# Attention on one core: the product with the values is issued one unit later, in two halves of 256 queries, with four buffers of exponentials

## The chip, the cores and the metric

The kernel runs on one core of a Trainium2 chip, in one launch. The metric is the device time of the whole launch in microseconds (us). Engines are named as in the profile: PE is TensorE, PEld its weight loads, DVE is VectorE, ACT is ScalarE, POOL is GpSimd, SP is SyncE, which issues most DMAs.

## The reference, cut to what matters

The input x is 4 x 1024 x 256 floats. It is layer-normalised to xn; the output is x plus an attention of xn plus a mixture of experts of xn. The change lies in the attention:

```
q = rope(split(xn @ Wq + bq)); k = rope(split(xn @ Wk + bk)); v = split(xn @ Wv + bv)   # 4 batches x 16 heads x 1024 x 16
scores  = einsum('bhnd,bhmd->bhnm', q, k) / sqrt(256)
weights = softmax(scores, axis=-1)
inter   = einsum('bhnm,bhmd->bhnd', weights, v)      # then joined over the heads, @ Wo + bo
```

The mixture of experts (8 experts, the best 1024 tokens of each, hidden size 1024) shares nothing with the change but the routing, which is finished on the side during the attention's first group.

## The kernel before, in words

Three blocks follow each other: `norm_stage` (normalise, project, rotate, start the routing), `attention_stage`, and `output_stage` (output projection, experts). The change touches `attention_stage` only.

The 64 pairs of batch and head are worked in 16 **groups** of 4 heads (HG = 4). A group has 16 **units** (UNITS): unit u takes half u // 8 of the queries (512 of them) and tile u % 8 of the keys (128 of them), for all four heads. So a unit holds four **tiles**, numbered 4u to 4u+3, one for each head, each of 128 keys by 512 queries.

Each query's maximum has to be known before its exponentials. So every group is worked twice on PE. First `scores` (L982) makes 32 score tiles of 128 queries by 1024 keys, each as two matmuls of 512 columns, and `take_max` (L1145) on DVE reduces each to a maximum. Then `scores_t` (L969) makes the transposed tile with two more rows of contraction that hold the negated maximum, `ACT.Exp` (L1127) on ACT turns it into exponentials in SBUF (buffer `pt`), and `outputs` (L997) multiplies these with the values. `scores` runs 12 units ahead of the group's own units and is spread over the units of the group in front, two score tiles (four matmuls) to a unit.

The matmuls of L969 and L982 contract over 50 and 48 rows, and each head's operands lie in the upper or the lower 64 partitions, so a matmul of L969 and one of L982 from different partition halves can run side by side. The product of L997 contracts over all 128 rows and gives 17 columns (16 values and the sum of the exponentials) for each of four heads, at PSUM partitions 0, 32, 64 and 96. In float32 each of these four products is two matmul records in the trace, so a unit has eight: four of a first pass, four of a second.

**PSUM.** Four banks hold score tiles, two slots of two banks (SB). Three banks (TB) hold transposed tiles in rotation: tile n needs the bank of tile n-3, so its exponential must be done (`bank_free`, L842 to L856). One bank (OB = 7) collects the products.

**The order of the work** is written out by hand for each engine, with semaphores. On PE, `group` (L1046 to L1088) goes through the units; block u issues the transposed tiles of unit u+1 (`next(ahead)`, four times), the four score matmuls (`step(0)` to `step(3)`), and `outputs` of unit u:

```
tile 0; tile 1; step 0; tile 2; step 1; outputs(u); tile 3; step 2; step 3
```

Here "tile 0" stands for the first transposed tile of unit u+1, and so on. `step 0` waits until DVE has reduced the score tile two before (`max_done`), `outputs` until all four exponentials of its unit are done (`exp_done`).

**On ACT** (`group`, L1116 to L1131) a unit is four exponentials. `pt` has two buffers, so unit u waits for `pv_done` of unit u-2. At the end of each half (8 units) the finished products are copied out of bank 7 by `copy_outputs` (L1110 to L1114). The copy waits for the last product of the half; the first product of the next half waits for the copy (`o_copied`, L994). The copy stands behind the third exponential of units 0 and 8.

**Blocks 4 and 12** (TURN_B, TURN_A) hold extra work: `turn_outputs` (L1001 to L1009) transposes a copied half back with four PE transposes into a score slot, `normalise` (L1165, L1169) on DVE divides by the sums, `split_max` (L1155, L1157) on DVE prepares the negated maxima, `turn_max` (L1015) transposes them on PE, and ACT and SP put them into the rows of the query operand (L1108, L876), which the next half needs.

**SP** loads the operands of the group after next (`load`) behind counts of `st_ready`, and the values (`load_values`) behind `pv_done` of the group's last unit.

Of the kernel before, what the change touches and what calls it, by code (L numbers as in the profile page):

```python
# [26 lines left out]
ACT = mybir.ActivationFunctionType  # L27
AX_X = mybir.AxisListType.X

P = 128  # L30
B, S, D = 4, 1024, 256
H, DH = 16, 16
# [8 lines left out]
HG = 4  # L41
GROUPS = B * H // HG
QT = S // P
HALF = S // 2
VW = 32
# [3 lines left out]
HP = 2  # L49
ROWS = P // HP  # L50
HEAD_OF = (2, 0, 3, 1)
T_ORDER = (2, 0, 1, 3)
ROW = D + E + 1
BITS = 30
COUNTS = 31
# [6 lines left out]
SCALE = float(D) ** -0.5  # L62
# [710 lines left out]
def attention_stage(nc, ctx, a, keep, stacks, route, xrow, slots_dram):  # L773
    def sb(name, shape, dt=F32):
        return ctx.enter_context(nc.sbuf_tensor(name, shape, dt))

    def sem(name):
        return ctx.enter_context(nc.semaphore(name))

    ps = keep.psum  # L780
    SB, TB, OB = 0, 4, 7
    qst, kst, vgr, in_stack, in_late, values_in = \
        stacks.qst, stacks.kst, stacks.vgr, stacks.landed, stacks.landed_late, stacks.values_in
    pt = sb("pt", [P, 2, HG, HALF])
    mx = sb("mx", [P, 2, HG, QT // 2])
    negm = sb("negm", [P, 2, MROWS, HG, QT // 2])
    mrow = sb("mrow", [MROWS * HG * QT // 2, 2, P], F32R)
# [27 lines left out]
    exp_done = sem("exp_done")  # L815
    pv_done = sem("pv_done")
# [7 lines left out]
    o_copied = sem("o_copied")  # L824
# [6 lines left out]
    UNITS = 2 * QT  # L831
# [4 lines left out]
    TURN_A, TURN_B = 12, 4  # L836
# [3 lines left out]
    BANK = {item: n % 3 for n, item in enumerate(ITEMS)}  # L840
# [23 lines left out]
    def turn_slot(half):  # L864
        return FIRST_TILES if half == 0 else SLOTS - 1

    with nc.Block() as block:
# [90 lines left out]
        def _(pe):  # L958
            def scores_t(g, par, u, last):

                half, kt = u // QT, u % QT
                for n, j in enumerate(T_ORDER):
                    if n == 0 and u % QT == 0:
# [21 lines left out]
                        last.then_inc(s_ready, 1)  # L985
                    yield

            def outputs(g, par, turns, u):
                half, kt = u // QT, u % QT
                if u == 0:  # L990
                    pe.wait_ge(values_in[par], turns * 16 + 16)
                if kt == 0 and not (isinstance(g, int) and g == 0 and half == 0):

                    pe.wait_ge(o_copied, g * 2 + half)  # L994
                pe.wait_ge(exp_done, g * (UNITS * HG) + (u + 1) * HG)
                for j in range(HG):
                    last = pe.matmul(ps[VW * j:VW * j + DH + 1, OB, :], vgr[:, par, kt, j, :],  # L997
                                     pt[:, u % 2, j, :], start=(kt == 0), stop=(kt == QT - 1))
                last.then_inc(pv_done, 1)

            def turn_outputs(g, half, last):  # L1001

                at = turn_slot(half)
                bank = SB + 2 * (at % 2)
                pe.wait_ge(max_done, g * SLOTS if last else g * SLOTS + (at - 1))
                pe.wait_ge(o_copied, g * 2 + (half - 1))
                for t in range(QT // 2):
                    done = pe.transpose(ps[:, bank, t * P:(t + 1) * P], osb[:, half, t * P:(t + 1) * P], keep.ident[:, :])
                done.then_inc(o_t, 1)  # L1009
# [27 lines left out]
            def tiles_of_scores(g, par, u, last):  # L1037


                if u >= LAG and not last:  # L1040
                    return [(g + 1, 1 - par, 2 * (u - LAG) + n) for n in range(2)]
                if u < LAG:
                    return [(g, par, 2 * (u + UNITS - LAG) + n) for n in range(2)]
                return []

            def group(g, par, turns, first, last):  # L1046

                for u in range(UNITS):
                    tiles = tiles_of_scores(g, par, u, last)
                    if u == LAG and not last:  # L1050
                        pe.wait_ge(in_stack[1 - par], (turns + par) * (16 * NLOAD) + 16 * NLOAD)
                    if u == LAG + QT and not last:
                        pe.wait_ge(in_late[1 - par], (turns + par) * (16 * NLATE) + 16 * NLATE)
                    if u + 1 < UNITS:
                        ahead = scores_t(g, par, u + 1, last)
                    else:
                        ahead = scores_t(g + 1, 1 - par, 0, False) if not last else iter(())
                    halves = [tile for of in tiles for tile in [scores(*of)] * 2]

                    def step(n):  # L1060
                        for tile in halves[n * len(halves) // 4:(n + 1) * len(halves) // 4]:
                            next(tile)

                    next(ahead, None)
                    if u == TURN_B and not first:
                        turn_outputs(g, 1, False)
                    if u == TURN_A:
                        turn_outputs(g + 1, 0, last)
                    next(ahead, None)
                    step(0)  # L1070
                    next(ahead, None)
                    step(1)
                    outputs(g, par, turns, u)
                    if u == TURN_B:
                        bank_free(pe, g, ("max", 1), last)
                        turn_max(g, 1, TB + BANK[("max", 1)])
                    if u == TURN_A and not last:
                        bank_free(pe, g, ("max", 0), last)
                        if first:
                            pe.wait_ge(r_slot_f, 1)  # L1080
                            for half in range(2):
                                turned = pe.transpose(ps[:, TB + BANK[("max", 0)], P * (half + 1):P * (half + 2)],
                                                      slot_f[:, half * P:(half + 1) * P], keep.ident[:, :])
                            turned.then_inc(r_slot_t, 1)
                        turn_max(g + 1, 0, TB + BANK[("max", 0)])
                    next(ahead, None)
                    step(2)
                    step(3)  # L1088

            group(0, 0, 0, True, False)  # L1090

            with pe.Fori(0, (GROUPS - 2) // 2) as i:
                group(i * 2 + 1, 1, i, False, False)
                group(i * 2 + 2, 0, i + 1, False, False)
            group(GROUPS - 1, 1, GROUPS // 2 - 1, False, True)
            turn_outputs(GROUPS, 1, True)

        @block.scalar
        def _(act):
            def rows_of_max(g, half, bank):  # L1100
                n = MROWS * HG * QT // 2
                act.wait_ge(neg_t, g * 2 + (half + 1))
                if isinstance(g, int) and g == 1 and half == 0:
                    act.wait_ge(r_slot, 1)
                if not (isinstance(g, int) and g == 0):

                    act.wait_ge(mrow_in[half], g * (16 * MROWS * HP))
                act.copy(mrow[:, half, :], ps[0:n, bank, 0:P]).then_inc(mrow_ready, 1)  # L1108

            def copy_outputs(g, half):  # L1110
                act.wait_ge(pv_done, g * UNITS + (half + 1) * QT)
                if not (isinstance(g, int) and g == 0):
                    act.wait_ge(o_t, g * 2 + (half - 1))
                act.copy(osb[:, half, :], ps[:, OB, :]).then_inc(o_copied, 1)  # L1114

            def group(g, first, last):  # L1116
                for u in range(UNITS):
                    if not (first and u < 2):

                        act.wait_ge(pv_done, g * UNITS + (u - 1))  # L1120
                    for n, j in enumerate(T_ORDER):
                        if u == TURN_B + 1 and n == HG - 1:
                            rows_of_max(g, 1, TB + BANK[("max", 1)])
                        if u == TURN_A + 1 and n == HG - 1 and not last:
                            rows_of_max(g + 1, 0, TB + BANK[("max", 0)])
                        act.wait_ge(st_ready, g * (UNITS * HG) + (u * HG + n + 1))
                        act.activation(pt[:, u % 2, j, :], ps[:, TB + BANK[("tile", u * HG + n)], :], ACT.Exp, scale=SCALE).then_inc(exp_done, 1)  # L1127
                        if u == 0 and n == 2 and not first:
                            copy_outputs(g - 1, 1)
                        if u == QT and n == 2:  # L1130
                            copy_outputs(g, 0)  # L1131

            rows_of_max(0, 0, FIRST_BANK)
            group(0, True, False)
            with act.Fori(0, GROUPS - 2) as i:
                group(i + 1, False, False)
            group(GROUPS - 1, False, True)
            copy_outputs(GROUPS - 1, 1)

# [541 lines left out]
```

## Time and profile before

| what | us |
|---|---|
| median of 3 runs | 1325.48 |
| lowest, highest | 1325.36, 1333.95 |
| profiled execution, its own time | 1326.65 |
| profiled execution, span | 1325.0 |

| engine | busy us of the span | share |
|---|---|---|
| PE | 1212.9 | 92% |
| PEld | 691.1 | 52% |
| DVE | 1048.0 | 79% |
| ACT | 759.1 | 57% |
| POOL | 523.2 | 39% |

How to read it: the first exponential of the attention starts at 173.8 us and the last transposes of its products near 894.5 us, so more than half of the span is this stage. Matmul records overlap, and their length includes the way through the array, so what counts on PE is the distance from start to start. "50\*128" behind a matmul are its rows of contraction and its columns of weights.

### The profile page before, as it was taken

Reading aid. Unit: us, or ns where it says so; the run is one execution under the profiler, and the core shown is the slowest. Engines: PE = TensorE matmul, PEld = TensorE weight load, DVE = VectorE, ACT = ScalarE, POOL = GpSimd, SP = SyncE. Lnnn points to the kernel's source line nnn. Section 1 sums busy time; section 2 is a strip of 40 time slices with the busy share of each in tenths; the row PEclk is TensorE's granted clock in tenths of the full one; section 3 lists DMA queues with packets and bytes.
Section 4 is the critical chain, followed back from the end, with each engine's and each line's share of the span. In section 5 each row is a group of like instructions: output and inputs, shape, how many; then the busy total and the mean of one; then the engine's idle time right before and its main releaser. Section 6 shows DMA issues by size and latency. Waiting matters only on the chain. (4 is left out here: it accounts for less than half of the span.)

```text
span 1325.0 us, 23444 instructions
## 1 busy us (share of the span) xinstructions
PE 1212.9 (92%) x6822; PEld 691.1 (52%) x6822; DVE 1048.0 (79%) x1354; ACT 759.1 (57%) x1392; POOL 523.2 (39%) x534
## 2 busy tenths in 40 slices
PE   5977699999999999999999999988899999999997
PEld 4755333333333333333333333326688888888886
DVE  7599878888988888888888888815668668767864
ACT  5655146787777777777777787872423322412320
POOL 3542102766767666664000000004443454355343
PEclk9999568999999999999999999999999999999999
DMA  9357501232222222231111011007623533453422
GB/s 256 69 205 247 176 13 47 76 83 75 70 80 76 76 71 77 72 87 47 45 43 52 28 45 41 1 1 243 212 28 106 133 65 80 119 100 55 109 32 32
DMA packets 113809, 115.09 MB, mean 87 GB/s; under 512 B 39889, under 2 KB 87772, under 8 KB 113760
## 3 DMA queue, kind: packets, MB, share of 16 engines
q1 hardware_dynamic: 90672, 92.86, 23.5%
q0 software_dynamic: 23088, 21.66, 8.8%
q8 instruction: 20, 0.33, 0.1%
q14 instruction: 29, 0.24, 0.1%
HBM read 67.00 MB, written 68.44 MB: 102 GB/s over the span
## 5 line engine op out<-in xcount | busy, mean ns | idle before, releaser
L1145 DVE TENSOR_REDUCE mx<-psum 128x1 f32<-128x1024 f32 x512 | 606.9, 1220 | 77.1 <-PE psum L982 75.0
L1127 ACT ACTIVATE pt<-psum 128x512 f32<-128x512 f32 x1024 | 535.9, 602 | 135.5 <-PE psum L969 128.9
L982 PE MATMUL psum<-kst,qst 48*128 48x512 f32 x1024 | 406.7, 479 | 18.3 <-DVE mx L1145 14.3
L969 PE MATMUL psum<-qst,kst 50*128 50x512 f32 x1024 | 384.8, 454 | 35.1 <-ACT pt L1127 19.1
L969 PEld LDWEIGHTS psum<-qst,kst 50*128 50x128 f32 x1024 | 170.5, 187 | 325.3 <-ACT pt L1127 293.6
L940 POOL DMA_INDIRECT slot_rows<-stage,where x256 | 250.7, 979 | 100.4 <-issue 68.9
L997 PE MATMUL psum<-pt,vgr 128*17 128x512 f32 x2048 | 273.8, 607 | 0.7 <-ACT pt L1127 0.7
L982 PEld LDWEIGHTS psum<-kst,qst 48*128 48x128 f32 x1024 | 172.5, 192 | 51.7 <-DVE mx L1145 37.3
L1510 PE MATMUL psum<-w_high_low,h_high 128*128 128x512 f32 x512 | 181.1, 397 | 0.0
L1512 PE MATMUL psum<-w_high_low,h_low 128*128 128x256 f32 x512 | 144.4, 282 | 0.0
L1387 POOL COPY turn<-heads 128x256 f32 (+1 forms) x32 | 18.4, 582 | 296.8 <-PEq L1468 279.4
L1422 POOL DMA_INDIRECT out<-yout,ids x64 | 99.5, 1554 | 80.8 <-DVE yout L1638 67.2
L1561 ACT ACTIVATE hidden<-psum,b 128x1024 f32<-128x1024 f32 x64 | 71.3, 1117 | 95.0 <-PE psum L1497 64.0
L1510 PEld LDWEIGHTS psum<-w_high_low,h_high 128*128 128x128 f32 x512 | 96.3, 188 | 22.5
L1621 DVE CAST h_high<-hidden 128x1024 fp32r<-128x1024 f32 x64 | 74.3, 1160 | 40.6 <-ACT hidden L1561 40.6
L1512 PEld LDWEIGHTS psum<-w_high_low,h_low 128*128 128x128 f32 x512 | 96.3, 188 | 0.0
L1623 DVE TENSOR_TENSOR h_low<-hidden,h_high 128x1024 fp32r<-128x1024 f32 x64 | 78.4, 1226 | 2.2
L1556 ACT CAST w_high_low<-w 128x2048 fp32r<-128x2048 f32 x8 | 15.3, 1907 | 107.1 <-PE psum L1512 107.1
L1631 DVE TENSOR_TENSOR ysum<-psum,b 128x256 f32<-128x256 f32 x64 | 27.0, 421 | 59.7 <-PE psum L1512 59.7
L1497 PE MATMUL psum<-x_high,w_high 128*128 128x512 f32 x256 | 69.7, 394 | 3.0 <-ACT hidden L1561 1.8
L997 PEld LDWEIGHTS psum<-pt,vgr 128*17 128x17 f32 x2048 | 34.0, 95 | 68.0 <-ACT pt L1127 42.5
L1497 PE MATMUL psum<-x_low,w_high 128*128 128x512 f32 x256 | 68.6, 390 | 0.0
(141 smaller groups left out, 1161.9 us busy)
## 6 DMA issues: line engine op xcount, KB each, us to landing
w<-in_W SPq DMA_DIRECT2D x16, 1024.0 KB, 6.8
qst<-q_parts SPq DMA_DIRECT2D x192, 64.0 KB
kst<-k_parts SPq DMA_DIRECT2D x192, 64.0 KB
rows<-slot_rows SPq DMA_DIRECT2D x8, 1060.0 KB, 5.7
q_parts<-parts SPq DMA_DIRECT2D x16, 512.0 KB, 2.9
k_parts<-parts SPq DMA_DIRECT2D x16, 512.0 KB, 2.8
vgr<-values SPq DMA_DIRECT2D x16, 272.0 KB, 3.0
stage<-xrow POOLq DMA_DIRECT2D x32, 132.5 KB, 2.5
```

The lines of the kernel that those rows point to most:

```text
L940: pool.indirect_dma_start(out=slots_dram[:, :], out_offset=bass.IndirectOffsetOnAxis(ap=where[:, par, e:e + 1], axis=0), in_=stage[:, par, ...
L969: pe.matmul(ps[:, TB + BANK[("tile", u * HG + n)], :], kst[rows, par, j % HP, kt // 4, kt % 4 * P:(kt % 4 + 1) * P], qst[rows, par, half, ...
L982: last = pe.matmul(ps[:, SB + 2 * (slot_of(s) % 2) + half, :], qst[rows, par, qt // 4, j % HP, qt % 4 * P:(qt % 4 + 1) * P], kst[rows, par ...
L997: last = pe.matmul(ps[VW * j:VW * j + DH + 1, OB, :], vgr[:, par, kt, j, :], pt[:, u % 2, j, :], start=(kt == 0), stop=(kt == QT - 1))
L1127: act.activation(pt[:, u % 2, j, :], ps[:, TB + BANK[("tile", u * HG + n)], :], ACT.Exp, scale=SCALE).then_inc(exp_done, 1)
L1145: dve.tensor_reduce(mx[:, qt // 4, j, qt % 4:qt % 4 + 1], ps[:, SB + 2 * (slot_of(s) % 2):SB + 2 * (slot_of(s) % 2) + 2, :] .rearrange("p ...
L1422: pool.indirect_dma_start(out=out_rows, out_offset=bass.IndirectOffsetOnAxis(ap=ids[:, k, t:t + 1], axis=0), in_=yout[:, t, :], in_offset= ...
L1497: done = pe.matmul(ps[:, 2 * (f % 2) + half, :], w[:, kc, chunk], x[:, kc, half * 512:(half + 1) * 512], start=(n == 0), stop=(n == len(pa ...
L1510: pe.matmul(ps[:, OUT[t % 4], :], hh[:, f, slots], w2hl[:, f, :, :].rearrange("p a d -> p (a d)"), start=(f == 0), stop=False)
L1512: done = pe.matmul(ps[:, OUT[t % 4], 0:D], hl[:, f, slots], w2hl[:, f, 0, :], start=False, stop=(f == FC - 1))
L1621: dve.tensor_copy(hh[:, f, :], hidden[:, f % 2, :]).then_inc(h_high, 1)
L1623: dve.tensor_tensor(hl[:, f, :], hidden[:, f % 2, :], hh[:, f, :].bitcast(F32), ALU.subtract).then_inc(h_parts, 1)
```

## The change

- `outputs` takes a further argument `part`: each call multiplies 256 of the 512 queries, part 0 with the waits, part 1 with the increment of `pv_done`. Its matmul records become twice as many, each with half the columns.
- On PE the product of unit u-1, not of unit u, is issued in block u: part 0 behind tile 1 and step 1, part 1 at the end of the block. Block 0 issues that of the last unit of the group before. Behind the last group both parts of its last unit follow by themselves.
- The steps stand between the tiles: tile 0, step 0, tile 1, step 1, part 0, tile 2, step 2, tile 3, step 3, part 1. In blocks 4 and 12 it is tile 0, tile 1, `turn_outputs`, step 0, step 1, part 0, tile 2, step 2, `turn_max`, tile 3, step 3, part 1.
- `T_ORDER` goes from (2, 0, 1, 3) to (0, 1, 2, 3), which decides the partition half of each tile.
- `pt` has four buffers in place of two, so ACT waits for the product of four units before.
- ACT's copy of a finished half stands behind the second exponential of units 1 and 9.

```
-T_ORDER = (2, 0, 1, 3)
+T_ORDER = (0, 1, 2, 3)
...
+    PT = 4
...
-    pt = sb("pt", [P, 2, HG, HALF])
+    pt = sb("pt", [P, PT, HG, HALF])
...
-            def outputs(g, par, turns, u):
+            def outputs(g, par, turns, u, part):
...
+                queries = slice(part * (HALF // 2), (part + 1) * (HALF // 2))
                 for j in range(HG):
-                    last = pe.matmul(ps[VW * j:VW * j + DH + 1, OB, :], vgr[:, par, kt, j, :],
-                                     pt[:, u % 2, j, :], start=(kt == 0), stop=(kt == QT - 1))
-                last.then_inc(pv_done, 1)
+                    last = pe.matmul(ps[VW * j:VW * j + DH + 1, OB, queries], vgr[:, par, kt, j, :],
+                                     pt[:, u % PT, j, queries], start=(kt == 0 and part == 0), stop=(kt == QT - 1 and part == 1))
+                if part == 1:
+                    last.then_inc(pv_done, 1)
...
                     next(ahead, None)
-                    if u == TURN_B and not first:
-                        turn_outputs(g, 1, False)
-                    if u == TURN_A:
-                        turn_outputs(g + 1, 0, last)
+                    if u == TURN_A or (u == TURN_B and not first):
+                        next(ahead, None)
+                        if u == TURN_B:
+                            turn_outputs(g, 1, False)
+                        else:
+                            turn_outputs(g + 1, 0, last)
+                        step(0)
+                    else:
+                        step(0)
+                        next(ahead, None)
+                    step(1)
+                    of = (g, par, turns, u - 1) if u > 0 else None if first else (g - 1, 1 - par, turns, UNITS - 1)
+                    if of:
+                        outputs(*of, 0)
                     next(ahead, None)
-                    step(0)
-                    next(ahead, None)
-                    step(1)
-                    outputs(g, par, turns, u)
+                    step(2)
                     if u == TURN_B:
...
                     next(ahead, None)
-                    step(2)
                     step(3)
+                    if of:
+                        outputs(*of, 1)
...
+            for part in range(2):
+                outputs(GROUPS - 1, 1, GROUPS // 2 - 1, UNITS - 1, part)
             turn_outputs(GROUPS, 1, True)
...
-                    if not (first and u < 2):
-                        act.wait_ge(pv_done, g * UNITS + (u - 1))
+                    if not (first and u < PT):
+                        act.wait_ge(pv_done, g * UNITS + (u - PT + 1))
...
-                        if u == 0 and n == 2 and not first:
+                        if u == 1 and n == 1 and not first:
                             copy_outputs(g - 1, 1)
-                        if u == QT and n == 2:
+                        if u == QT + 1 and n == 1:
                             copy_outputs(g, 0)
```

## Rows read from the trace of the kernel before

**Rows 1.** Costliest groups of the page: busy us, mean ns, idle before, releaser.
```profile
L1145 DVE TENSOR_REDUCE mx<-psum 128x1 f32<-128x1024 f32 x512 | 606.9, 1220 | 77.1 <-PE psum L982 75.0
L1127 ACT ACTIVATE pt<-psum 128x512 f32<-128x512 f32 x1024 | 535.9, 602 | 135.5 <-PE psum L969 128.9
```

**Rows 2.** Windows: one whole group (busy us of each engine, instructions, granted clock).
```profile
482.81:527.30 44.49, 41.89 (x268) 16.30 (x266) 39.67 (x41) 34.99 (x70) 30.26 (x36) 1.00 0.27 76
```

**Rows 3.** Timeline of PE, an ordinary unit: start us, busy us, instruction.
```profile
502.48 1.05 PE L997 MATMUL psum<-pt,vgr 128*17 128x512 f32 x8
503.47 0.49 PE L969 MATMUL psum<-qst,kst 50*128 50x512 f32 x1
503.47 0.50 PE L982 MATMUL psum<-kst,qst 48*128 48x512 f32 x1
503.80 0.39 PE L969 MATMUL psum<-qst,kst 50*128 50x512 f32 x1
...
504.04 0.40 PE L969 MATMUL psum<-qst,kst 50*128 50x512 f32 x1
...
504.65 0.49 PE L969 MATMUL psum<-qst,kst 50*128 50x512 f32 x1
...
505.07 0.62 PE L997 MATMUL psum<-pt,vgr 128*17 128x512 f32 x4
```

**Rows 4.** Timeline of ACT, then DVE, in the same unit.
```profile
504.00 2.06 ACT L1127 ACTIVATE pt<-psum 128x512 f32<-128x512 f32 x4 [0.53 <-PE psum L969]
506.59 0.60 ACT L1127 ACTIVATE pt<-psum 128x512 f32<-128x512 f32 x1 [0.52 <-PE psum L969]
...
504.24 2.36 DVE L1145 TENSOR_REDUCE mx<-psum 128x1 f32<-128x1024 f32 x2 [0.24 <-PE psum L982]
```

**Rows 5.** Timeline of PE in the last group, where no score tiles are left.
```profile
884.69 0.39 PE L969 MATMUL psum<-qst,kst 50*128 50x512 f32 x1
885.01 1.05 PE L997 MATMUL psum<-pt,vgr 128*17 128x512 f32 x8
...
887.60 1.05 PE L997 MATMUL psum<-pt,vgr 128*17 128x512 f32 x8
```

**Rows 6.** Timeline of PEld: the eight weight loads of one unit's product.
```profile
502.48 0.13 PEld L997 LDWEIGHTS psum<-pt,vgr 128*17 128x17 f32 x8 [0.24 <-ACT pt L1127]
```

**Rows 7.** Timeline of PE, then ACT, around the copy of a finished half.
```profile
494.52 1.05 PE L997 MATMUL psum<-pt,vgr 128*17 128x512 f32 x8
...
496.86 0.50 PE L969 MATMUL psum<-qst,kst 50*128 50x512 f32 x1 [0.27 <-ACT pt L1127]
...
497.29 1.05 PE L997 MATMUL psum<-pt,vgr 128*17 128x512 f32 x8
...
495.72 0.59 ACT L1114 COPY osb<-psum 128x512 f32<-128x512 f32 x1 [0.19 <-PE psum L997]
496.20 2.07 ACT L1127 ACTIVATE pt<-psum 128x512 f32<-128x512 f32 x4
```

**Rows 8.** Timeline of PE in a block with the turns.
```profile
506.72 0.66 PE L1008 MATMUL psum<-ident,osb 128*128 128x128 f32 x4
507.30 0.50 PE L969 MATMUL psum<-qst,kst 50*128 50x512 f32 x1
508.10 0.50 PE L982 MATMUL psum<-kst,qst 48*128 48x512 f32 x1 [0.30 <-DVE mx L1145]
...
509.75 0.28 PE L1015 MATMUL psum<-ident,negm 128*32 128x128 f32 x1
509.96 0.49 PE L969 MATMUL psum<-qst,kst 50*128 50x512 f32 x1
```

**Rows 9.** Timeline of DVE in the same block.
```profile
506.82 1.23 DVE L1145 TENSOR_REDUCE mx<-psum 128x1 f32<-128x1024 f32 x1 [0.23 <-PE psum L982]
508.18 0.18 DVE L1155 TENSOR_SCALAR negm<-mx 128x16 fp32r<-128x16 f32 x1
...
508.50 0.26 DVE L1165 RECIPROCAL den<-psum 128x16 f32<-128x16 f32 x1
508.92 0.42 DVE L1169 TENSOR_TENSOR heads<-psum,den 128x256 f32 x1 [0.17 <-DVE den L1165]
509.26 1.21 DVE L1145 TENSOR_REDUCE mx<-psum 128x1 f32<-128x1024 f32 x1
```

**Rows 10.** Windows: the start of the attention (columns as in rows 2).
```profile
175.00:188.50 13.50, 13.50 (x54) 4.62 (x53) 7.76 (x9) 7.64 (x16) 0.00 (x0) 0.50 0.00 0
```

More of the change, by code:

```diff
@@ L986, in scores @@
                     yield
-            def outputs(g, par, turns, u):
+            def outputs(g, par, turns, u, part):
                 half, kt = u // QT, u % QT
[L990 to L995, printed above, removed]
+                if part == 0:
+                    if u == 0:
+                        pe.wait_ge(values_in[par], turns * 16 + 16)
+                    if kt == 0 and not (isinstance(g, int) and g == 0 and half == 0):
+                        pe.wait_ge(o_copied, g * 2 + half)
+                    pe.wait_ge(exp_done, g * (UNITS * HG) + (u + 1) * HG)
+                queries = slice(part * (HALF // 2), (part + 1) * (HALF // 2))
                 for j in range(HG):
-                    last = pe.matmul(ps[VW * j:VW * j + DH + 1, OB, :], vgr[:, par, kt, j, :],
-                                     pt[:, u % 2, j, :], start=(kt == 0), stop=(kt == QT - 1))
-                last.then_inc(pv_done, 1)
+                    last = pe.matmul(ps[VW * j:VW * j + DH + 1, OB, queries], vgr[:, par, kt, j, :],
+                                     pt[:, u % PT, j, queries], start=(kt == 0 and part == 0), stop=(kt == QT - 1 and part == 1))
+                if part == 1:
+                    last.then_inc(pv_done, 1)
             def turn_outputs(g, half, last):
@@ L1126, in group @@
                         act.wait_ge(st_ready, g * (UNITS * HG) + (u * HG + n + 1))
-                        act.activation(pt[:, u % 2, j, :], ps[:, TB + BANK[("tile", u * HG + n)], :], ACT.Exp, scale=SCALE).then_inc(exp_done, 1)
-                        if u == 0 and n == 2 and not first:
+                        act.activation(pt[:, u % PT, j, :], ps[:, TB + BANK[("tile", u * HG + n)], :], ACT.Exp, scale=SCALE).then_inc(exp_done, 1)
+                        if u == 1 and n == 1 and not first:
                             copy_outputs(g - 1, 1)
-                        if u == QT and n == 2:
+                        if u == QT + 1 and n == 1:
                             copy_outputs(g, 0)
```

## The prediction

> **What bounds the kernel now.** I read the page's costliest groups first [rows 1]: DVE's reductions and ACT's exponentials carry the attention, and both show idle time that PE ended (75.0 and 128.9 us). Then one whole group as a window [rows 2]: 44.49 us, PE busy 41.89, DVE 39.67, ACT 34.99. No engine but PE is near full, and PE's busy time contains waits that overlapping records hide. So I read one unit from start to start [rows 3, 4]. The unit is 505.07 - 502.48 = 2.59 us, and it is a loop between PE and ACT:
>
> - product to the next tile 3: 503.47 - 502.48 = 0.99;
> - that tile to its exponential: 504.00 - 503.47 = 0.53;
> - that exponential until tile 2 of the next unit starts, which needs its bank: 504.65 - 504.00 = 0.65;
> - tile 2 to the next product: 505.07 - 504.65 = 0.42.
>
> 0.99 + 0.53 + 0.65 + 0.42 = 2.59, the whole unit. In the last group, where DVE has no reductions left, the unit is still 887.60 - 885.01 = 2.59 [rows 5]. So DVE does not bound; the loop does, and the product stands inside it because it waits for the exponentials just made.
>
> A half group (8 units) is 44.49 / 2 = 22.24 us [rows 2]. Eight units of 2.59 are 20.72. The copy adds 497.29 - 494.52 - 2.59 = 0.18 [rows 7]; the rest, 1.34, belongs to the block with the turns.
>
> **The change, part by part.**
>
> *The ordinary block.* The product is now of exponentials one unit old, so its wait ends nothing, and the loop above is cut. What is late next: PE's own work, in order. From rows 3 and 5:
>
> - a pair (tile and step side by side) right behind a product, its weights loaded in the open: 503.80 - 503.47 = 0.33;
> - a pair behind a pair: 504.04 - 503.80 = 0.24;
> - a pair with loaded weights and then a product: 885.01 - 884.69 = 0.32;
> - a whole product and the next pair: 0.99. Its columns are 4 x 512 cycles at 2.4 GHz (granted clock 1.00, [rows 2]) = 0.853 for two passes, four heads side by side. Half the queries take 0.427 off: 0.56.
>
> A new block is twice (0.33 + 0.32 + 0.56) = 2.42, and with the third decimals that these two-digit starts lose I take 2.44. The bounds of the half product: 0.49 (half of 0.99, were nothing fixed in it) and 0.99 (were nothing saved by halving). I take 0.56 because the fixed part is visible: 0.99 - 0.853 = 0.13 at its end and 0.32 - 0.24 = 0.08 ahead of it, and neither depends on the number of queries.
>
> This is where the change pays. A change between the row-halved matmuls and the product costs 0.08 in and 0.13 out, and the next pair 0.09 more (0.33 against 0.24) for open weight loads: 0.30 us. There is one such round trip in a unit now, and two afterwards. The Trainium skill (TensorEngine Tiling (Array Packing), Key Properties) says that a change of the tiling mode drains the TensorE; it speaks against halving, and the trace agrees with these gaps. Were switching free, the block would be 2.44 - 0.60 = 1.84 and DVE's two reductions (2.36, rows 4) would set the pace.
>
> Do ACT and DVE hold this block? Put its start at 0: pair 0 at 0, pair 1 at 0.33, part 0 at 0.66, pair 2 at 1.22, pair 3 at 1.55, part 1 at 1.88, next block 2.44. Exponentials start 0.53 behind a tile (0.43 where its record is the short 0.39 one) and follow each other at (2.06 - 0.62) / 3 = 0.48 [rows 3, 4]: 0.53, 1.01, 1.75, 2.23; each frees its bank 0.65 later: 1.18, 1.66, 2.40, 2.88. Tile 3 (1.55) needs the first, the next block's tiles 0, 1 and 2 (2.44, 2.77, 3.66) the others: slack from 0.37 upwards. DVE's reductions become ready at 0.77 and 1.99, take 1.14 each (two in 2.36, the last drawn out to 1.22) and free their slots at 2.0 and 3.3, needed at 2.44 and 3.66. So PE alone sets 2.44, covered by nothing, and DVE idles only 2.44 - 2.28 = 0.16. Gain: 0.15 a unit; over 256 units -38 us.
>
> *Four buffers of `pt`, T_ORDER, SP.* The wait for the product four units back ends early: nothing. T_ORDER puts tiles 0 and 1 into the lower half beside steps of the upper, tiles 2 and 3 the other way: the pairs of today. `load_values` waits one block longer and still has a group of time; `put_max` behind it on SP is wanted only at block 5. POOL's scatter shares nothing with it. All nothing.
>
> *The copy of a finished half.* Its last product now ends block 0 (or 8). ACT's copy stands behind the exponential of unit 1, tile 1, which starts at 1.01 of that block. The product's part 1 starts at 1.88 and its record ends 1.05 - 0.43 = 0.62 later, 2.50. Then by rows 7: the copy starts 495.72 - 495.57 = 0.15 behind it, the next exponential 0.48 behind the copy, and the tile that needs its bank 496.86 - 496.20 = 0.66 later: 2.50 + 0.15 + 0.48 + 0.66 = 3.79. That exponential is unit 1's tile 2, and its bank is wanted by tile 1 of block 1, which would start at 2.77. PE waits 1.0 and then loads weights in the open, 0.1: **1.1 us** for each copy, against 0.18 now. All that stands behind it on PE (step 1, both parts) waits too; what the stall covers is nothing, for PE is the bound. Bounds: 0.18 (as now) and 1.5 (the whole copy, 0.59, ahead of the next exponential's start instead of 0.48, and a late start of the tile after). It is a chain through program order, so I take 1.1. 31 copies: 0.92 x 31 = +29 us.
>
> *The turn blocks.* Tiles 0 and 1 and steps 0 and 1 now run alone, from the same partition half: tile 0 0.33, tile 1 0.32, four transposes to the next matmul 507.30 - 506.72 = 0.58, step 0 0.33, step 1 0.32, part 0 0.56, pair 2 in the open and a full-height matmul behind it 0.42, the transpose of the maxima 509.96 - 509.75 = 0.21 [rows 8], pair 3 in the open 0.42, part 1 0.56: 4.05 to 4.09. Over an ordinary block +1.65, against 1.34 now. DVE beside it: after its reduction, split and normalise take 509.26 - 508.05 = 1.21 [rows 9] and fit before pair 2 (2.47), but closely: its result frees the slot at about 2.38. Bounds: 1.34 and 2.2 (with DVE's block of 1.21 half in the open). I take 1.65, the sum. 31 of them: +10 us.
>
> *The start.* Until 188.5 us the granted clock is 0.50, the 1.2 GHz level, and PE is busy throughout [rows 10]. There a second round trip of switches has nothing to win back: estimated at 0.3 to 0.5 us for 4 units, +1 to 2 us.
>
> Sum: -38 + 29 + 10 + 1 = **+2 us** on the profiled 1326.65, which lies 1.2 above the median of 1325.48; on the median's scale **1327**. In one half group: 8 x 2.44 + 1.1 + 1.65 = 22.27 against 22.24.
>
> **The rivals.**
>
> *The copy does not stall PE (faster).* If ACT's wait is met about as early as now, each copy costs 0.18 and 29 us come back: 1298. For it: the copy of before waits only 0.19 [rows 7], and ACT has 0.5 us of slack in a block of 2.44 to make up for a wait. Against it: in the new order it stands in front of an exponential whose tile has been ready since 1.75. Chance 0.11.
>
> *DVE's pace (faster).* If switching costs less for half products, down to 0.49 each, the block sinks to DVE's 2.36: -0.08 x 256 = -20 us, 1307. Against it: the gaps in rows 3 and 5 do not depend on columns. Chance 0.11.
>
> *Half products do not halve (slower).* A pass of half the columns lasts 0.213 us; the four weight loads for the second pass must fit into it. The eight loads of a product occupy 0.13 us in all [rows 6], side by side, which speaks against. Were they one after another at about 0.1, a pass would be near 0.4 and each half 0.17 longer: 0.34 a block, +87 us, 1414. It decides from 0.05 us a block on (13 / 256), that is once a half product takes 0.585 in place of 0.56; I hold an excess of about 0.1 a block, 1353, for the commonest form. The same price holds if PE is not fed fast enough: a group has 268 matmuls and as many loads in 44.49 us [rows 2], 0.083 us each; the new block wants 48 in 2.44, 0.051 each. Chance 0.2.
> The Trainium skill (TensorE: Matmul & The Clock Gate, Wait — 56ns, not 53.3ns?) gives about 62 ns for each matmul when the sequencer decodes it in software; 24 of them would be an estimated 1.5 us and fit. No row here shows that price.
>
> *The loop stays (slower).* If the block is 2.59 in spite of the later product, because a bank or slot is freed later than I drew it, the gain of 38 us is missing and the two costs remain: 1366. Rows 3 and 4 give a slack of 0.37 against it. Chance 0.06.
>
> **How the numbers follow.** My sum 0.52, the two faster rivals 0.22, the two slower ones 0.26. A measurement of this kernel can tell 1% (13 us) from no change. The sum's own range is 1314 to 1340: 0.03 in the block is 8 us, 0.3 in copies or turns 9 us. The range for 8 in 10 reaches to the faster rivals and to the small form of the slower one: 1300 to 1352. Faster by over 1% 0.22, within 1% 0.52, slower by over 1% 0.26.
>
> **What would show it.** In the changed trace: ordinary blocks 2.44 from part 0 to part 0, the starts inside at 0.66 and 1.88; half products of 0.56 to the next pair; ACT idle up to 1 us before L1114, and once in eight units tile 1 released by ACT about 1.0 late; a turn block of 4.1; a group of 44.5. DVE idle in an ordinary block 0.16. The prediction is wrong if L969 behind L1114 starts without a wait, if L997's starts within a half are not 0.23 apart, or if idle PE time ended by DVE appears in ordinary blocks.

## The result, and the profile after

| | before | after |
|---|---|---|
| median of 4 runs, us | 1326.49 | 1394.14 |
| lowest to highest, us | 1325.36 to 1333.95 | 1385.25 to 1397.47 |
| profiled execution, span, us | 1325.0 | 1383.6 |

The ratio is 1.049, with a 95% interval of 1.042 to 1.055: the change makes the kernel slower by 4.9%. The forecast was 1327, range 1300 to 1352. The profiled execution is the fastest of the four, 58.6 us above the one before. In all that follows, medians are of all runs of a kernel and ratios of its fast runs alone, without the slow ones that lie over 1.5% above its fastest (two of four in e8, two of ten in e9, two of the seventeen of before measured beside e5, e6 and e7).

The page of the changed kernel: its span, the granted clock of PE in 40 slices, and the queue q8, which fetches instructions (packets, MB, share). Below them are the same two rows of before.

```profile
span 1383.6 us, 27545 instructions
PEclk9999589997998989989999959986999999999999
q8 instruction: 78, 1.28, 0.4%
...
PEclk9999568999999999999999999999999999999999
q8 instruction: 20, 0.33, 0.1%
```

The queue moved 20 packets before and moves 78 now, while a second instruction queue, q14, moved 29 in both. The clock row of before has no digit below 9 from the eighth slice on. Here it dips again and again. The windows of the changed kernel give the stretches (us, busy of PE, PEld, DVE, ACT, POOL with instructions, granted clock, DMA share, GB/s): first one undisturbed group, then the six iterations of PE's loop that follow a jump back, then the last group.

```profile
556.11:600.69 44.58, 42.88 (x396) 15.67 (x394) 40.92 (x41) 35.84 (x69) 30.42 (x36) 1.00 0.28 78
...
309.98:408.33 98.35, 92.39 (x790) 33.03 (x788) 81.88 (x81) 71.68 (x136) 66.98 (x79) 0.91 0.27 73
408.33:504.81 96.48, 89.75 (x790) 32.55 (x788) 82.25 (x81) 71.69 (x137) 65.36 (x77) 0.95 0.26 74
504.81:600.69 95.88, 90.19 (x791) 32.37 (x788) 81.61 (x80) 71.69 (x137) 65.47 (x76) 0.95 0.27 73
600.69:696.29 95.60, 90.05 (x790) 32.39 (x788) 81.87 (x81) 71.69 (x136) 11.21 (x13) 0.95 0.17 46
696.29:790.85 94.56, 88.57 (x790) 31.97 (x788) 81.86 (x81) 71.69 (x137) 0.00 (x0) 0.96 0.15 42
790.85:896.46 105.61, 100.05 (x790) 35.09 (x788) 82.05 (x81) 71.76 (x137) 0.00 (x0) 0.84 0.11 30
896.46:950.00 53.54, 51.98 (x359) 17.96 (x361) 14.12 (x17) 35.65 (x67) 0.00 (x0) 0.76 0.01 1
```

An undisturbed group takes 44.58 us, against 44.49 [rows 2] and a forecast of 44.54. But an iteration holds two groups, 89.2 us, and none of the six takes less than 94.56. Their excess is 9.2 + 7.3 + 6.7 + 6.4 + 5.4 + 16.4 = 51.4 us, nearly all of the 58.6. The timeline of PE at one jump back shows what happens:

```profile
505.94 0.39 PE L970 MATMUL psum<-qst,kst 50*128 50x512 f32 x1
...
506.27 0.63 PE L1001 MATMUL psum<-pt,vgr 128*17 128x256 f32 x8
509.49 0.49 PE L970 MATMUL psum<-qst,kst 50*128 50x512 f32 x1 [2.60 <-issue]
...
512.46 0.79 PE L970 MATMUL psum<-qst,kst 50*128 50x512 f32 x1
...
516.66 1.05 PE L1001 MATMUL psum<-pt,vgr 128*17 128x256 f32 x8
...
518.79 1.05 PE L1001 MATMUL psum<-pt,vgr 128*17 128x256 f32 x8
```

The pair behind a half product should start 0.56 after it; it starts 3.22 after it, and "issue" says that PE waited for nothing that the profile shows. That it was an instruction that it lacked is what the experiments have to show. Then the block takes its second hit. From 511.6 on every matmul is longer (0.79 against 0.49), and a block takes (518.79 - 516.66) x 2 = 4.26 us in place of 2.44. The windows show the clock:

```profile
511.60:521.80 10.20, 9.66 (x56) 2.71 (x53) 5.63 (x6) 5.82 (x11) 6.37 (x9) 0.50 0.29 74
794.90:829.00 34.10, 33.16 (x173) 10.72 (x173) 17.78 (x18) 15.83 (x30) 0.00 (x0) 0.50 0.08 20
```

The granted clock is 0.50, the 1.2 GHz level, for 10.2 us behind this standstill and for 34.1 us behind the last.

### The profile page after: what moved, and what is told of

The parts are those of the page before. It is cut to its first block and busy times, and to the rows that moved or that the text cites. A ratio compares the mean times of both kernels' runs of the same rounds, so it can differ in the third digit from the quotient of the medians.

```text
span 1383.6 us, 27545 instructions
## 1 busy us (share of the span) xinstructions
PE 1277.1 (92%) x8870; PEld 698.8 (51%) x8870; DVE 1064.9 (77%) x1354; ACT 773.2 (56%) x1392; POOL 522.2 (38%) x534
## 5 line engine op out<-in xcount | busy, mean ns | idle before, releaser
L1160 DVE TENSOR_REDUCE mx<-psum 128x1 f32<-128x1024 f32 x512 | 623.1, 1223 | 103.1 <-PE psum L983 102.8
L1142 ACT ACTIVATE pt<-psum 128x512 f32<-128x512 f32 x1024 | 556.0, 597 | 170.2 <-PE psum L970 129.3
L970 PE MATMUL psum<-qst,kst 50*128 50x512 f32 x1024 | 416.9, 479 | 42.4 <-ACT pt L1142 24.5
L983 PE MATMUL psum<-kst,qst 48*128 48x512 f32 x1024 | 419.4, 484 | 9.0 <-DVE mx L1160 4.8
L1001 PE MATMUL psum<-pt,vgr 128*17 128x256 f32 x4096 | 343.3, 410 | 0.0
L970 PEld LDWEIGHTS psum<-qst,kst 50*128 50x128 f32 x1024 | 166.9, 196 | 295.3 <-ACT pt L1142 225.5
L983 PEld LDWEIGHTS psum<-kst,qst 48*128 48x128 f32 x1024 | 167.9, 199 | 27.9 <-DVE mx L1160 16.4
L1001 PEld LDWEIGHTS psum<-pt,vgr 128*17 128x17 f32 x4096 | 69.7, 97 | 192.9 <-issue 134.5
L1636 DVE CAST h_high<-hidden 128x1024 fp32r<-128x1024 f32 x64 | 69.4, 1085 | 40.8 <-ACT hidden L1576 40.8
L1638 DVE TENSOR_TENSOR h_low<-hidden,h_high 128x1024 fp32r<-128x1024 f32 x64 | 82.8, 1294 | 2.2
```

Of the source, the lines that this page charges most:

```text
L970: pe.matmul(ps[:, TB + BANK[("tile", u * HG + n)], :], kst[rows, par, j % HP, kt // 4, kt % 4 * P:(kt % 4 + 1) * P], qst[rows, par, half, ...
L983: last = pe.matmul(ps[:, SB + 2 * (slot_of(s) % 2) + half, :], qst[rows, par, qt // 4, j % HP, qt % 4 * P:(qt % 4 + 1) * P], kst[rows, par ...
L1001: last = pe.matmul(ps[VW * j:VW * j + DH + 1, OB, queries], vgr[:, par, kt, j, :], pt[:, u % PT, j, queries], start=(kt == 0 and part == 0 ...
L1142: act.activation(pt[:, u % PT, j, :], ps[:, TB + BANK[("tile", u * HG + n)], :], ACT.Exp, scale=SCALE).then_inc(exp_done, 1)
L1160: dve.tensor_reduce(mx[:, qt // 4, j, qt % 4:qt % 4 + 1], ps[:, SB + 2 * (slot_of(s) % 2):SB + 2 * (slot_of(s) % 2) + 2, :] .rearrange("p ...
L1638: dve.tensor_tensor(hl[:, f, :], hidden[:, f % 2, :], hh[:, f, :].bitcast(F32), ALU.subtract).then_inc(h_parts, 1)
```

## The experiments

My theory, called F in the expectations: PE's loop holds two groups, its body grew with the halves, and it no longer stays loaded, so it is fetched again in every iteration. I counted PE's records in the trace between two jumps back: 1281 in the kernel before, 1792 to 1796 in the changed one. All later counts are of this kind. The jump itself, the branch record of the loop in the trace, takes 0.2 us in the kernel before and 3.4 to 3.9 us in the changed one.

**e1: the changed kernel without the loop.**

```
-            with pe.Fori(0, (GROUPS - 2) // 2) as i:
+            for i in range((GROUPS - 2) // 2):
```

> The changed kernel with PE's loop over pairs of groups written out (seven pairs one behind the other, no branch back); nothing else differs. Theory F (PE's loop body has grown from 1281 to about 1795 traced instructions and is now fetched again in every iteration, so PE stands 3.4 to 3.9 us at six branches back, and the clock granted after that is 0.50 for some 10 us and more): no standstill of PE above 1 us between groups, all groups at the 44.5 us of the undisturbed ones, 1335 to 1345 us. Rival C (the half products leave so many gaps on PE that the clock falls by itself): the clock falls as often as before, 1380 to 1395. Rival S (straight code costs a fetch wait as well): each group longer than 44.5.

Measured: 1341.07 us (7 runs), ratio 1.010 (1.007 to 1.014). Groups 1 to 14 took 44.6 to 44.8 each and the clock stayed at 1.00 throughout them:

```profile
PEclk9999558999999999999999999968999999999999
q8 instruction: 61, 1.00, 0.3%
...
544.32:588.89 44.57, 42.87 (x396) 15.67 (x394) 40.92 (x41) 35.85 (x68) 29.42 (x36) 1.00 0.28 77
```

The order, the halves and the buffers are those of the changed kernel; only the jump is gone, with some 200 register instructions an iteration that the loop needed, and with them 53 us. (e2 loses these instructions too and gains nothing.) Fetching alone is no cost: seven packets arrived between 410 and 500 us in straight code, with no standstill. Rival C (the halves lower the clock by themselves) and rival S (straight code waits too) fall for the middle of the attention. The low clock in slices 5 to 7 and near the end of the attention remains (below).

**e2: control, the kernel before without the loop** (the same edit).

> Control: the kernel before, with PE's loop over pairs of groups written out in the same way. Theory F: its loop body was not fetched again, so nothing is gained: 1326 us, groups 44.5. Rival S: straight code costs fetch waits, slower than 1326. If it were faster than 1326 by some us, the branch back costs something in the kernel before too.

Measured: 1326.84 us (10 runs), ratio 1.002 (0.999 to 1.004). Before the change the loop cost nothing.

**e3: the kernel before with halves back to back.**

```
+                for part in range(2):
+                    queries = slice(part * (HALF // 2), (part + 1) * (HALF // 2))
+                    for j in range(HG):
+                        last = pe.matmul(ps[VW * j:VW * j + DH + 1, OB, queries], vgr[:, par, kt, j, :],
+                                         pt[:, u % 2, j, queries], start=(kt == 0 and part == 0), stop=(kt == QT - 1 and part == 1))
```

> The kernel before with each product issued as two halves of 256 queries, back to back in the old place: loop body as long as in the changed kernel (about 1795), order, buffers and number of mode switches as before. Theory F: ordinary units stay 2.59 to 2.61, but six branches back stand 3 to 4 us each and the clock falls after them: 1360 to 1385 us. Rival O (the new order of the work, not its length in instructions, is what costs): 1326 to 1330.

Measured: 1361.43 us (4 runs), ratio 1.026 (1.020 to 1.032). The body has 1793 records. Ordinary units take 2.59 to 2.62, so halves back to back cost next to nothing where they run, and all six jumps stand (PE's timeline, then the windows ahead of, in and behind one):

```profile
507.47 0.91 PE L969 MATMUL psum<-qst,kst 50*128 50x512 f32 x2 [2.67 <-issue]
...
490.00:503.00 13.00, 12.35 (x109) 5.82 (x107) 11.41 (x14) 9.73 (x19) 8.15 (x11) 1.00 0.27 74
503.60:507.30 3.70, 1.20 (x15) 0.34 (x7) 2.21 (x2) 1.57 (x3) 2.29 (x4) 0.95 0.50 135
507.30:521.00 13.70, 13.53 (x81) 5.77 (x85) 6.72 (x6) 6.95 (x14) 9.14 (x11) 0.51 0.34 85
```

With the order of before and nothing but a longer body, 35 us of loss are there, and a new order is not needed for it. But the clock does not fall behind every standstill. Behind five of e3's jumps it was at the half level for 3.4 to 13.7 us. Behind the sixth, at 791 us, PE stood as long as elsewhere (3.0 us from start to start), and the clock stayed at 1.00 to the end of the loop: that iteration took 91.7 us, the other five 94.1 to 97.0.

**e5 and e8: two doses of length.** The changed kernel, loop kept. In e5 the groups of even number use whole products behind tile 1, in e8 only their last eight units do.

```
e5 +                if par == 0:
e8 +                if par == 0 and u >= QT:
   +                    if part == 0:
   +                        for j in range(HG):
   +                            last = pe.matmul(ps[VW * j:VW * j + DH + 1, OB, :], vgr[:, par, kt, j, :],
   +                                             pt[:, u % PT, j, :], start=(kt == 0), stop=(kt == QT - 1))
   +                        last.then_inc(pv_done, 1)
   +                    return
```

> Dose of the loop's length: the changed kernel, loop kept, with half products only for the groups of odd number, whole ones (behind tile 1) for the even ones. PE's body is then about 1540 traced instructions, between 1281 (not fetched again) and 1795 (fetched again). Theory F with room for about 2000: no standstill at the branches, groups 44.6 and 45.0 by turns, 1330 to 1342 us. Theory F with room for less than 1540: six standstills of over 3 us, 1355 to 1390. Rival C (half products lower the clock): half of the loss of the changed kernel, clock falls in odd groups away from the branches, 1350 to 1365.

> Second dose of the loop's length: the changed kernel, loop kept, half products in the groups of odd number and in the first eight units of the even ones, whole ones in the last eight: a body of about 1665 traced instructions. Theory F: it lies between 1537 (not fetched again) and 1793 (six standstills). If the room is near 1793, no standstill and about 1340 us; if it is nearer to 1537, six standstills of over 3 us and a half clock behind each, 1365 to 1390 us. Rival: the fetching grows with the number of instructions without an edge: a third to a half of the standstill time of the changed kernel.

| kernel | records in the body | PE stands at the jump | instruction packets (q8) | us (median) |
|---|---|---|---|---|
| before | 1281 | no | 20 | 1326.0 to 1328.7 |
| e5 | 1538 | no | 22 | 1341.80 |
| e8 | 1666 | 6 times | 77 | 1399.82 (1380.04 to 1411.92) |
| after | about 1794 | 6 times | 78 | 1394.14 |

It is an edge and not a slope: e8 stands as long as the changed kernel, [2.77 <-issue] in the one here, and in the trace its body is fetched in nine packets in one iteration, as the changed kernel's is (the second row below, from 410.80 to 505.85 us), where before and e5 fetched none on q8 from 311 to 860 us.

```profile
414.61 0.49 PE L970 MATMUL psum<-qst,kst 50*128 50x512 f32 x1 [2.77 <-issue]
...
q8 instruction: 9, 0.15, 0.6%
```

The room lies between 1538 and 1666 of these records. It was fewer than the 2000 that I allowed in the expectation of e5. e5 came out as expected: two groups took 89.54 us and the kernel 1341.80, 0.9% above before (0.5% to 1.2%), with no fall of the clock inside the loop and one in its last group (below). e8's four runs have their median above the 1365 to 1390 that I expected. In its trace PE stands a second time behind four of the six jumps, 1.7 to 2.4 us from start to start, a few us after the first standstill; the reason is open.

**e4: late, but whole.** The product of the unit before, all 512 queries behind tile 1.

```
-                queries = slice(part * (HALF // 2), (part + 1) * (HALF // 2))
+                if part == 0:
+                    for j in range(HG):
+                        last = pe.matmul(ps[VW * j:VW * j + DH + 1, OB, :], vgr[:, par, kt, j, :],
+                                         pt[:, u % PT, j, :], start=(kt == 0), stop=(kt == QT - 1))
+                    last.then_inc(pv_done, 1)
```

> The changed kernel with whole products: each unit's product one unit later, all 512 queries behind tile 1, nothing at the end of the block. Loop body again as long as before (1281). Theory F and the sum of my prediction: no standstill at the branch, PE needs 0.33 + 0.32 + 0.99 + 0.24 x 2 = 2.1 us a unit and DVE's two reductions set 2.3 to 2.4; a copy costs 0.3, a turn 1.4 to 1.7: a group 41 us, 1270 to 1285 us. Rival O (late products as such cost time): above 1326.

Measured: 1335.52 us (10 runs), ratio 1.008 (1.005 to 1.011), far above the 1270 to 1285 that I expected. No standstill; the unit is still 2.59. PE's and ACT's timelines:

```profile
513.40 1.05 PE L1001 MATMUL psum<-pt,vgr 128*17 128x512 f32 x7
514.37 0.49 PE L970 MATMUL psum<-qst,kst 50*128 50x512 f32 x1
...
515.56 0.49 PE L970 MATMUL psum<-qst,kst 50*128 50x512 f32 x1
...
515.98 1.05 PE L1001 MATMUL psum<-pt,vgr 128*17 128x512 f32 x8
...
514.90 2.06 ACT L1141 ACTIVATE pt<-psum 128x512 f32<-128x512 f32 x4 [0.53 <-PE psum L970]
517.50 1.09 ACT L1141 ACTIVATE pt<-psum 128x512 f32<-128x512 f32 x2 [0.53 <-PE psum L970]
```

By the wording of its expectation rival O (above 1326) is what was measured, but it is small: a group takes 44.94 in place of 44.49, some 7 us in all, and the clock falls in the last group (below). Where the 0.45 of a group goes is open. The unit is the old loop, term by term: product to the next tile 0.97 to 0.99, tile to exponential 0.53, exponential to the tile that needs its bank 515.56 - 514.90 = 0.66, that tile to the next product 0.42. The product stands in the loop because it lies between two tiles on PE, and the three banks tie these tiles together through ACT. Its own wait for the exponentials was not the tie. So lateness alone cuts nothing, and by e3 neither do two halves that lie in one hole. The changed kernel has the halves in two holes between tiles, 0.56 each in place of one of 0.99, and its unit is 2.44. Two holes without the lateness were not tried.

**e6: the copy behind the third exponential, and e7: the turn behind tile 0.** Both without the loop; e7 has both edits.

```
e6  -                        if u == 1 and n == 1 and not first:
    +                        if u == 1 and n == 2 and not first:
    ...
    -                        if u == QT + 1 and n == 1:
    +                        if u == QT + 1 and n == 2:
e7                       if u == TURN_A or (u == TURN_B and not first):
    -                        next(ahead, None)
    ...
                             step(0)
    +                        next(ahead, None)
```

> The changed kernel with PE's loop written out, and ACT's copy of a finished half behind the third exponential of units 1 and 9 in place of the second. By the sum of my prediction the chain from the last half product over the copy then reaches tile 2 of the block, wanted at 3.66, at 3.79 and not tile 1 at 2.77: a copy costs 0.2 instead of 1.1 us, a clean group 42.7 in place of 44.56, 31 x 0.9 = 28 us less than the unrolled one's 1341: 1313. Rival: the stall at the copy is from something else (the bank of the products itself), nothing changes: 1341.

> As e6_copy_third, and in blocks 4 and 12 the turn of the outputs comes behind tile 0 and not behind tile 1, so that tile 1 and step 0 run side by side. By the sum: one matmul of 0.24 to 0.33 us less on PE in each of 31 turn blocks, of which DVE's normalise (which frees the slot 0.1 before it is wanted) takes back 0.1 to 0.2: a clean group 0.2 to 0.5 us shorter than in e6, 3 to 8 us in all. If DVE takes all of it back: as e6.

Measured: e6 1304.67 us (6 runs), ratio 0.982 (0.976 to 0.988); e7 1299.04 us (6 runs), ratio 0.978 (0.973 to 0.983). One clean group of each:

```profile
486.15:529.25 43.10, 42.82 (x396) 15.70 (x394) 40.92 (x41) 35.86 (x68) 29.67 (x35) 1.00 0.29 79
...
520.94:563.59 42.65, 42.37 (x396) 15.49 (x394) 40.77 (x41) 36.05 (x69) 28.21 (x34) 1.00 0.30 79
```

Moving the copy by one exponential takes 44.57 - 43.10 = 1.47 us off a group, 0.73 for each copy. I had expected 0.9 and so 42.7; half product part 0 of block 1 must wait for the copy too, and in e6 it starts 0.10 after the copy's end (490.71 + 0.59), with a gap of 0.17 ahead of it. The profile puts this gap down to "issue", so that it is the copy's is a reading of the times:

```profile
490.71 0.59 ACT L1129 COPY osb<-psum 128x512 f32<-128x512 f32 x1 [0.30 <-PE psum L1001]
...
491.40 0.63 PE L1001 MATMUL psum<-pt,vgr 128*17 128x256 f32 x8 [0.17 <-issue]
```

That e6 still lies below the 1313 that I expected is no merit of the copy: 0.73 for each of 31 copies is some 23 of the 36 us between e1 and e6. The profiled execution of e6 also had no fall of the clock in its last group, and e1's had.

The earlier turn takes off another 0.45, 0.2 for each turn block, as expected. e7 lies 27 to 30 us below the kernel before (1325.99 and 1328.67 us, its medians in two measurements).

**e9: e7's order with the loop kept.**

> The fastest order so far (e7_turn_early, 1299 us) with PE's loop over pairs of groups kept, as the changed kernel has it. Theory F: the same clean groups of 42.65, but six standstills and the half clock behind them, 45 to 65 us more: 1345 to 1365 us. Rival (the loop is harmless in an order without the stall at the copy): 1299.

Measured: 1348.87 us (10 runs), ratio 1.011 (1.007 to 1.016): six standstills, 50 us more than e7. This lies in the 1345 to 1365 that I expected. The loop alone turns a gain of 2.2% into a loss of 1.1%.

## Why the prediction was wrong, point by point

- **The ordinary block.** 2.44 forecast, 2.44 measured: half products start at 500.52, 501.75 and 502.96 in the timeline of the changed kernel, and the pair behind one starts 0.56 later. The price of a half product (0.56, from 0.99 less half the columns) was right, and so were the gaps of a mode change, which the page that I cited (the Trainium skill, TensorEngine Tiling (Array Packing), Key Properties) names a drain. The rival that halves do not halve, that of DVE's pace and that of the loop that stays (2.59) are out, and by the point on the copy so is that of a copy that does not stall. So no rival stood for what happened: that the third allowed times up to 1414 was for another mechanism, and would have been right by luck.

```profile
500.52 0.63 PE L1001 MATMUL psum<-pt,vgr 128*17 128x256 f32 x8
501.08 0.50 PE L970 MATMUL psum<-qst,kst 50*128 50x512 f32 x1
...
501.75 0.63 PE L1001 MATMUL psum<-pt,vgr 128*17 128x256 f32 x8
```

- **The reason given for it was partly wrong.** I wrote that the product stands in the loop because it waits for the exponentials just made, and that its lateness cuts the loop. e4 shows that lateness alone leaves 2.59. I got the right block because I rebuilt it from PE's order and checked the banks, and these have the halves in them. There the right number was luck in part.
- **The copy.** 1.1 forecast. Measured: from part 0 of block 0 to part 0 of block 1 it is 562.24 - 558.68 = 3.56 in place of 2.44, so 1.12. The chain was the one described (ACT's and PE's timelines):

```profile
558.68 0.63 PE L1001 MATMUL psum<-pt,vgr 128*17 128x256 f32 x8
...
560.67 0.59 ACT L1129 COPY osb<-psum 128x512 f32<-128x512 f32 x1 [1.03 <-PE psum L1001]
561.15 2.07 ACT L1142 ACTIVATE pt<-psum 128x512 f32<-128x512 f32 x4
...
561.80 0.50 PE L970 MATMUL psum<-qst,kst 50*128 50x512 f32 x1 [0.85 <-ACT pt L1142]
...
562.24 0.63 PE L1001 MATMUL psum<-pt,vgr 128*17 128x256 f32 x8
```

- **The turn block.** 4.05 to 4.09 forecast; 572.99 - 568.89 = 4.10 measured, and DVE's normalise stayed just ahead of its use (it ended at 570.64 + 0.42 = 571.06, and pair 2 started at 571.36).

```profile
568.89 0.73 PE L970 MATMUL psum<-qst,kst 50*128 50x512 f32 x2
569.55 0.66 PE L1013 MATMUL psum<-ident,osb 128*128 128x128 f32 x4
...
572.99 0.50 PE L970 MATMUL psum<-qst,kst 50*128 50x512 f32 x1
```

- **The step that failed** is the one that is not in the sum: what the doubled records of the product do to the code itself. I counted them (48 to a block in place of 32) and asked only whether PE can be fed at that pace, in the third rival: 0.051 us each. I took that for the whole question. That the loop's body grows from 1281 to 1794 records, and that a jump back needs its target still loaded, had no term and no rival. The rows were there to be read: the instruction queue moved 20 packets before, and in PE's loop of before none, which says that this loop stayed loaded; whether it would after growing by 40% was the question to ask. The price is 51.4 us in the six iterations, where the sum had nothing.
  The Trainium skill (Runtime: NRT & Kernel Launch, Instruction fetch mechanics) says that instructions come in blocks of 16 KiB, fetched ahead in straight order, and that a taken branch whose target is no longer held stalls until its page is fetched. The trace agrees: 20 packets are 0.33 MB, straight code hides the fetches (e1), and the jump stands about 3 us. The same section of the Trainium skill gives PE 2048 instructions of room; here a body of 1666 records was already fetched anew, so the measurement decides, for this loop, on less.
- **How the 51 us divide.** At the jump read above PE lost 3.22 - 0.56 = 2.7 us, and the other five are alike; six times that are 16. The rest is the clock. The granted clocks of the six iterations (0.91, 0.95, 0.95, 0.95, 0.96, 0.84) put 88 us at the half level, and there a block takes 4.26 in place of 2.44, a loss of 0.43 of the time: 38 us. Together 54, an estimate, against 51.4 measured.
- **What else is in the 58.6.** By the jumps in the two traces, the first came 6.4 us earlier than before (310.8 against 317.1), the six iterations took 52.8 longer (586.5 against 533.8), and what follows the last jump took 12.2 longer, with the clock at 0.76 in the last group: -6.4 + 52.8 + 12.2 = 58.6. Most of the 6.4 goes with the clock: it rose at 183.9 us and stayed up until the first jump, where before it rose at 188.6 and was at the half level once more from 219.3 to 226.1. These 4.7 + 6.8 = 11.5 us, by the 0.43 above, are an estimated 5 us. The +1 to 2 us forecast for the start cannot be told apart from that.

**What stays open.** In the last group, where PE has no score tiles, the clock also fell without any jump in the profiled executions of after, e1, e4, e5 and e8, and in that of e2 at its very end (from 885.8 us), but not in those of before, e3, e6, e7 and e9. e4's last group issues ordinary blocks with the same starts as before's and fell all the same, and e2 differs from before only by the loop. In e1 it was 27.3 us at the half level, an estimated 12 us by the 0.43 above, which could be most of what e1 lies above the forecast of 1327; but that execution, with 1349.34 us the slowest of e1's seven, was also at the half level until 211.3 us, in the first group. Nothing I ran tells what decides either. That the clock falls in the middle of the attention because of the standstills rests on e1, e5, e6 and e7, which have no standstill and no fall there, and on after, e3, e8 and e9, which have both, but for the sixth standstill of e3, behind which there was no fall. A standstill of another origin was not tried.

## What to carry to other kernels

Before pricing a change that splits instructions inside a hardware loop, count the instructions of the loop's body on that engine, and look at whether the instruction queue is silent while the loop runs; past an edge, every jump back of this kernel cost some 2.7 us of standstill and, in all cases but one, the half clock after it. Writing the loop out removed both. And the loop of this unit was cut when the hole between two tiles that share a bank rotation became shorter; making the work in the hole older did not do it.

## What the runs showed of the hardware that I had not expected

PE's loop of 1538 traced records (e5) runs with no fetch and no standstill. One of 1666 (e8) is fetched in nine packets of 16 KB in an iteration, and its jump takes 3.4 to 4.0 us in place of 0.2. In straight code fetches cost nothing measurable: e2 has 45 packets in place of 20 and takes 1326.84 us against 1325.99. In the changed kernel, the standstill of 2.6 us that ended at 509.49 was followed by the 1.2 GHz level from 511.6 on. Behind the six standstills this level held for 6.8 to 34 us, although PE was busy again: in the longest, for 33.16 of 34.10 us.
